# Perceiver block on one core: order of low parts, half products and gate around the last norms, and the value bias

## The chip, the cores and the metric

One NeuronCore of a Trainium2 chip runs the whole block. The metric is device time in microseconds from one launch; the median of three runs is given for the kernel before. TensorE (PE) multiplies, ScalarE (ACT) and VectorE (DVE) work on tiles in SBUF and PSUM, GpSimd (POOL) on tiles in SBUF, and SyncE (SP) issues nearly all DMAs. The engines have queues of their own and meet at semaphores.

## The reference

Two batches of 256 tokens with 256 channels pass three residual steps: cross attention of 16 heads over 4096 context positions with a mask, self attention inside groups of 16 tokens with biases on query, key and value, and an expert layer of 8 experts of which the two best are weighted and summed. All in float32.

```python
x = x + _L0_xattn_ref(_layernorm(x, axis=-1), ctx_1024, ctx_1024, wq, wk, wv, wo, mask)
x = x + _L0_attn_ref(_layernorm(x, axis=-1), Wq, bq, Wk, bk, Wv, bv)     # v = xh @ Wv.T + bv
x = x + _L0_ffn_ref(_layernorm(x, axis=-1), gate_w, gate_up_w, down_w)
# ffn: logits = x @ gate_w; softmax; top 2; per expert h = silu(x@gate) * (x@up); out = h @ down
```

## The kernel before

**Stages.** Sixteen context chunks are projected to keys and values (to about 120 us). Then 256 steps go through 32 heads (batch and head) in pairs: scores, exponential on ACT, mask on POOL or as a bias on PE, values on PE. The steps of batch 1 stand last; in the last of them (`late_steps`) batch 0's output projection and self attention are interleaved. Behind the steps comes batch 1's output projection, its self attention, and then the experts, which take both batches at once.

**High and low parts.** The projections of the context and the experts split each float32 operand into a rounded high part (ACT copies it to float32r) and a low part (the difference). `product` (L1326) multiplies high by high, high by low and low by high. Low parts of the expert weights are made on POOL: `low_up` (L700, 128x2048) and `low_down` (L706, 128x1024). Low parts of activations are made on DVE.

**Expert 0 in halves.** Expert 0's up product is done by batch: `up_half(b, f)` (L1634), four tiles f for each batch b, 12 instructions of 256 columns each. Batch 0's tiles can run while batch 1 is still in self attention.

**Norms.** A norm is statistics and `variance` on DVE, a power on POOL (`rstds`, L584), then two tiles of `norm_tile` (L969) on DVE: float32 from SBUF to SBUF with a mean and an inverse deviation per partition. `norm_batch(n, b)`: n = 1, 3 are the norms before self attention of batch 0 and 1; n = 2, 4 those before the experts. `xn_ready` counts norm tiles: T = 4 from the start, then TB = 2 for each norm. PE transposes them in `turn_first` and `turn_second` (both through L1309).

**PE's order behind the steps** (L1628 to L1664): the last fold, turn_second(0), turn_attn, project_attn(1), gate_logits(0), up_half(0, 0) and (0, 1), turn_first(1), self_project(1, 0) and (1, 1), self_scores(1), self_values(1), up_half(0, 2), turn_weights(1), self_output(1), up_half(0, 3), turn_second(1), then batch 1's halves with gate_logits(1) behind the first.

**POOL's order behind the steps** (L712 to L722): rstds(2), low_up(0, 0), rstds(3), low_up(0, 1), rstds(4), two low_down, then the loop. `low_up` waits only for ACT's high part.

**DVE's order** (L1205 to L1226): norm of batch 0 for the experts, `normalise` (the attention tiles of the last heads, `attn_ready`), low_batch(0), add_attention and statistics of batch 1, read_logits(0), norm_batch(3, 1), self attention of batch 1, norm_batch(4, 1), the half products.

**The value bias** is a third matmul of one row in `self_values` (L1538): a row of ones times `bias_v`, which is loaded once as one row. `copy_values` (L1134) copies the sum from PSUM to SBUF.

**SP.** Inside the loop over the experts, SP waits for `up_split` before it loads the next up weights and for `down_split` before the next down weights (L560 to L566).

Of the kernel before, what the change touches and what calls it, by code (L numbers as in the profile page):

```python
# [24 lines left out]
ALU = mybir.AluOpType  # L25
# [3 lines left out]
P = 128  # L29
B, Q, E, S = 2, 256, 256, 4096  # L30
H, D = 16, 16
NH = B * H
T = B * Q // P
KIN = E // P
# [149 lines left out]
def perceiver_block(nc, x, ctx_in, mask_q, mask_k, wq, wk, wv, wo, sq, bq, sk, bk, sv, bv, gate_w, up_w, down_w, out):  # L184
# [4 lines left out]
    with ExitStack() as ctx:  # L189
        def sb(name, shape, dt=F32):  # L190
            return ctx.enter_context(nc.sbuf_tensor(name, shape, dt))
# [9 lines left out]
        xnT = sb("xnT", [P, KIN, B * Q])  # L201
# [16 lines left out]
        rstd = sb("rstd", [P, T])  # L218
        neg_half = sb("neg_half", [P, T])
        bias_qk = sb("bias_qk", [P, 2, KIN])  # L220
        bias_v = sb("bias_v", [1, E])
        ones_row = sb("ones_row", [1, P])
        group_bias = sb("group_bias", [P, P // GROUP, GROUP])
        w_g = sb("w_g", [P, KIN, NE])
        rank = sb("rank", [P, NE])
# [72 lines left out]
        self_w = V_flat[:, 6144:6144 + 3 * KIN * E].rearrange("p (w a n) -> p w a n", w=3, a=KIN)  # L298
# [3 lines left out]
        def early(first, n):  # L302
# [3 lines left out]
        TB = T // B  # L306
# [6 lines left out]
        v2 = [early(1024, 512).rearrange("p (t e) -> p t e", t=TB),  # L313
              V_flat[:, at + 1024:at + 1536].rearrange("p (t e) -> p t e", t=TB)]
# [16 lines left out]
        BANK = [ps_a[:, 0, 0:512], ps_a[:, 0, 512:1024], ps_a[:, 1, 0:512], ps_a[:, 1, 512:1024],  # L331
                ring[:, 0, :], ring[:, 1, :], ring[:, 2, :], ps_v[:, :]]
# [3 lines left out]
        wv_in, wo_in, small_in = (sem(n) for n in ("wv_in", "wo_in", "small_in"))  # L336
# [53 lines left out]
        def tiles_of(b):  # L390

            return slice(b * TB, (b + 1) * TB)
# [23 lines left out]
        def _(sp):  # L416
# [10 lines left out]
            sp.dma_start(w_o[:], wo).then_inc(wo_in, 16)  # L427
            sp.dma_start(bias_qk[:, 0, :], bq).then_inc(small_in, 16)
            sp.dma_start(bias_qk[:, 1, :], bk).then_inc(small_in, 16)
            sp.dma_start(bias_v[:], bv.rearrange("(o e) -> o e", o=1)).then_inc(small_in, 16)  # L430
            sp.dma_start(w_g[:], gate_w.rearrange("(a p) n -> p a n", p=P)).then_inc(small_in, 16)

            def load_context(c):
# [126 lines left out]
            with sp.Fori(0, NE // 2 - 1) as i:  # L560
                for s in range(2):
                    e = sp.snap(i * 2 + (s + 2))
# [11 lines left out]
        def _(pool):  # L574
# [9 lines left out]
            def rstds(n, tiles):  # L584

                pool.wait_ge(var_ready, n + 1)
                pool.tensor_tensor(rstd[:, tiles], var_eps[:, tiles], neg_half[:, tiles],
                                   ALU.pow).then_inc(rstd_ready, 1)
# [111 lines left out]
            def low_up(base, e):  # L700

                pool.wait_ge(up_high_ready, base + (e + 1))
                pool.tensor_tensor(up_low[:, e % 2], up_sb[:, e % 2], up_high[:, e % 2].bitcast(F32),
                                   ALU.subtract).then_inc(up_split, 1)
# [5 lines left out]
                                   ALU.subtract).then_inc(down_split, 1)  # L710

            rstds(2, tiles_of(0))  # L712
            low_up(0, 0)
            rstds(3, tiles_of(1))
            low_up(0, 1)
            rstds(4, tiles_of(1))
            for e in range(2):
                low_down(0, e)
            with pool.Fori(0, NE // 2 - 1) as i:
# [215 lines left out]
        def _(dve):  # L935
# [8 lines left out]
            def mark(ins):  # L944
                count[0] += 1
                ins.then_inc(dve_own, 1)
# [27 lines left out]
            def norm_batch(n, b):  # L974

                dve.wait_ge(rstd_ready, n + 1)
                for t in range(TB):
                    norm_tile(xn_of[b][:, t, :], TB * b + t)
# [2 lines left out]
            for n in range(NE):  # L981
                ins = dve.memset(rank[:, n:n + 1], float(NE - n))
            mark(ins)
            mark(dve.memset(ones_row[:], 1.0))
            def low_chunk(c):

                dve.wait_ge(ctx_high_ready, c + 1)
# [146 lines left out]
            def copy_values(b):  # L1134

                dve.wait_ge(v2_ps, b + 1)
                dve.tensor_copy(v2[b].rearrange("p t e -> p (t e)"), BANK[0]).then_inc(v2_ready, 1)

            def invert_sums(b):

# [21 lines left out]
            def read_logits(b):  # L1162

                dve.wait_ge(gate_ps, b + 1)
                mark(dve.tensor_copy(lg[:, 7, tiles_of(b), :],
                                     GATE_BANK[b][:, 0:TB * NE].rearrange("p (t n) -> p t n", t=TB)))
# [42 lines left out]
            low_batch(0)  # L1209
            tile_stats(TB, T, add_attention)  # L1210
            variance(tiles_of(1))
            read_logits(0)
            norm_batch(3, 1)
            self_maxima(1)
            copy_values(1)
# [2 lines left out]
            tile_stats(TB, T, add_self_attention)  # L1218
            variance(tiles_of(1))
            norm_batch(4, 1)  # L1220
            for f in range(FT):
                half_product(0, f)
            low_batch(1)
# [79 lines left out]
        def _(pe):  # L1303
# [13 lines left out]
            def turn_second(b):  # L1317

                pe.wait_ge(xn_ready, T + 2 * TB * b + 2 * TB)
                if b:  # L1320
                    pe.wait_ge(x2T_ready, 1)
                else:
                    pe.wait_ge(ring_done, TURN["scores", STEPS - 1, 1] + 1)
                turn_batch(BANK[2], b).then_inc(x2T_ps, 1)
# [204 lines left out]
            def self_values(b):  # L1529

                pe.wait_ge(small_in, 64)
                pe.wait_ge(qk2_ready, 2 * KIN * b + KIN)
                for t in range(TB):
                    out_t = BANK[0][:, t * E:(t + 1) * E]
                    for a in range(KIN):
                        pe.matmul(out_t, xnT[:, a, (TB * b + t) * P:(TB * b + t + 1) * P], self_w[:, 2, a, :],
                                  start=(a == 0), stop=False)
                    ins = pe.matmul(out_t, ones_row[:], bias_v[:], start=False, stop=True)  # L1538
                ins.then_inc(v2_ps, 1)

            def turn_weights(b):
# [7 lines left out]
            def self_output(b):  # L1549

                pe.wait_ge(p2T_ready, b + 1)
                for t in range(TB):
                    ins = pe.matmul(BANK[1][:, t * E:(t + 1) * E], p2T[b][:, t, :], v2[b][:, t, :],
                                    start=True, stop=True)
                ins.then_inc(o2_ps, 1)

            def gate_logits(b):

                pe.wait_ge(x2T_ready, b + 1)
                for t in range(TB):  # L1560
                    cols = slice((TB * b + t) * P, (TB * b + t + 1) * P)
                    for a in range(KIN):
                        ins = pe.matmul(GATE_BANK[b][:, t * NE:(t + 1) * NE], xnT[:, a, cols], w_g[:, a, :],
                                        start=(a == 0), stop=(a == KIN - 1))
                ins.then_inc(gate_ps, 1)
# [63 lines left out]
            turn_second(0)  # L1629
            turn_attn()  # L1630
            project_attn(1)
            gate_logits(0)

            def up_half(b, f):  # L1634

                for m in range(2):
                    for a in range(KIN):
                        col = m * F + f * P
                        ins = product(HALF_BANK[b][f][:, m * TQ:(m + 1) * TQ], up_high[:, 0, a, col:col + P],
                                      up_low[:, 0, a, col:col + P], xnT_high[:, a, columns(b)],  # L1640
                                      xnT_low[:, a, columns(b)], a == 0, a == KIN - 1)
                ins.then_inc(up_ps, 1)
# [7 lines left out]
            self_project(1, 1)  # L1650
            self_scores(1)
            self_values(1)
            up_half(0, 2)
            turn_weights(1)
            self_output(1)
            up_half(0, 3)
            turn_second(1)
            pe.wait_ge(xnT_split, 2)
            for f in range(FT):
# [79 lines left out]
```

## Time and profile before

| | |
|---|---|
| median of 3 runs | 684.13 us (683.33 to 688.29) |
| profiled execution, device time | 682.41 us |
| profiled execution, span from first to last instruction | 680.6 us |
| mean granted TensorE clock in it | 0.975 |
| PE busy | 646.5 us, 95% |
| DVE busy | 472.0 us, 69% |
| POOL busy | 435.0 us, 64% |
| ACT busy | 429.0 us, 63% |

The span is one execution of the program. A busy time is the sum of an engine's instructions; it says nothing on whether others waited for them. The granted clock is a share of TensorE's full speed, 2.4 GHz. A float32 matmul stands in the trace as two instructions and one weight load for each.

### The profile page before, as it was taken

What the parts mean: (1) busy time and instruction counts of PE and PEld (TensorE: products, weight loads), DVE (VectorE), ACT (ScalarE), POOL (GpSimd) and SP (SyncE); (2) the same over time, 40 slices, a digit from 0 to 9 for tenths busy, and PEclk for the clock granted to TensorE, in tenths of its full rate; (3) what the DMA queues carried; (4) which work ended last, traced back from release to release, by engine and by line L of the source; (5) the groups of instructions that cost most, each with busy time, mean ns of one, the idle gap of its engine ahead of it and who ended that gap; (6) DMA issues with size and microseconds to landing.
All of it is one profiled execution on the core that took longest, in us unless ns stands there. A gap on an engine that the chain in (4) does not pass through costs nothing.

```text
span 680.6 us, 14448 instructions
## 1 busy us (share of the span) xinstructions
PE 646.5 (95%) x5702; PEld 431.5 (63%) x5702; DVE 472.0 (69%) x816; ACT 429.0 (63%) x772; POOL 435.0 (64%) x252
## 2 busy tenths in 40 slices
PE   5999899999999999999999999998966699999998
PEld 4888777455555555555555555554645597888888
DVE  5454388888888888888899989986254554444443
ACT  4656343687888788887888887777551354444431
POOL 5455363788988898889888988888553115444410
PEclk9999899899999999999999999999987879999999
DMA  8789978544555455547974996220210103222000
GB/s 321 266 285 303 306 220 218 124 70 87 93 92 77 86 93 92 77 84 110 175 164 80 158 134 85 48 64 1 63 63 0 65 30 107 101 99 95 0 0 32
DMA packets 35119, 77.69 MB, mean 114 GB/s; under 512 B 7153, under 2 KB 17906, under 8 KB 30834
## 3 DMA queue, kind: packets, MB, share of 16 engines
q1 hardware_dynamic: 35058, 76.85, 48.6%
q8 instruction: 42, 0.69, 0.5%
q14 instruction: 19, 0.16, 0.1%
HBM read 55.32 MB, written 21.50 MB: 113 GB/s over the span
## 4 chain that ended last, share of the span: by engine, by line
PE 83%; DVE 4%; DMA 4%; ACT 3%; POOL 2%; SPq 2%; issue 1%; DVEq 0%; POOLq 0%; ACTq 0%
PE ps_v L1450 20%; PE ring L1433 15%; PE ps_a L1391 9%; PE ring L1420 6%; PE ring L1328 4%; PE ring L1329 4%; PE ring L1330 4%; PE ps_a L1328 3%; PE ps_a L1329 3%; PE ps_a L1330 3%; DMA ctx_raw<-ctx_in 3%; PE ps_v L1328 2%; PE ps_v L1330 2%; PE ps_v L1329 2%; PE ps_a L1515 1%
## 5 line engine op out<-in xcount | busy, mean ns | idle before, releaser
L1032 DVE CUSTOM_DVE_ANT_0 xnT<-ps_a,mask_bias 128x1024 bf16<-128x1024 f32 x256 | 310.5, 1222 | 50.7 <-PE ps_a L1391 47.6
L658 POOL TENSOR_TENSOR probs_main<-probs_main,mask_int 128x1024 int32<-128x1024 int32 x110 | 259.6, 2378 | 47.9 <-ACT probs_main L818 47.0
L818 ACT ACTIVATE probs_main<-ring 128x512 f32<-128x512 f32 x424 | 229.2, 596 | 58.0 <-PE ring L1433 48.1
L1391 PE MATMUL ps_a<-kst_late,qst 50*128 50x512 f32 x400 | 142.7, 448 | 0.0
L1433 PE MATMUL ring<-qst,kst_late 50*128 50x256 f32 x782 | 142.6, 304 | 0.0
L1433 PEld LDWEIGHTS ring<-qst,kst_late 50*128 50x128 f32 x782 | 103.0, 185 | 57.7 <-ACT probs_main L818 25.7
L1450 PE MATMUL ps_v<-probs_main,V 128*17 128x256 f32 x1760 | 136.8, 386 | 1.9 <-POOL probs_main L658 1.9
L709 POOL TENSOR_TENSOR down_low<-V,down_high 128x1024 fp32r<-128x1024 f32 x8 | 19.2, 2402 | 75.1 <-ACT down_high L870 75.1
L603 POOL TENSOR_TENSOR ctx_low<-ctx_raw,ctx_high 128x1024 fp32r<-128x1024 f32 x14 | 33.9, 2419 | 46.4 <-ACT ctx_high L737 46.2
L1391 PEld LDWEIGHTS ps_a<-kst_late,qst 50*128 50x128 f32 x400 | 58.4, 185 | 1.9 <-issue 1.1
L1420 PE MATMUL ring<-mask_turned,ident_bf 64*64 64x512 bf16 x494 | 54.2, 402 | 0.9 <-ACT probs_main L818 0.5
L1450 PEld LDWEIGHTS ps_v<-probs_main,V 128*17 128x17 f32 x1760 | 30.7, 95 | 33.6 <-POOL probs_main L658 2.9
L1420 PEld LDWEIGHTS ring<-mask_turned,ident_bf 64*64 64x64 bf16 x494 | 14.8, 103 | 52.8 <-ACT probs_main L818 44.8
L658 POOL TENSOR_TENSOR xn<-xn,mask_int 128x1024 int32<-128x1024 int32 x18 | 42.8, 2376 | 7.0 <-ACT xn L818 6.9
L818 ACT ACTIVATE xn<-ring 128x512 f32<-128x512 f32 x71 | 38.8, 596 | 10.4 <-PE ring L1433 8.7
L1328 PE MATMUL ps_a<-xnT_high,up_high 128*128 128x512 f32 (+1 forms) x100 | 39.3, 393 | 2.9 <-DVE hid_low L1270 1.4
L1433 PE MATMUL ring<-qst,kst_first 50*128 50x256 f32 x208 | 38.5, 309 | 0.8 <-ACT qst L827 0.6
L1391 PE MATMUL ps_a<-kst_first,qst 50*128 50x512 f32 x112 | 39.0, 456 | 0.0
L1329 PE MATMUL ps_a<-xnT_low,up_high 128*128 128x512 f32 (+1 forms) x100 | 38.8, 388 | 0.0
L1330 PE MATMUL ps_a<-xnT_high,up_low 128*128 128x512 f32 (+1 forms) x100 | 38.7, 387 | 0.0
L1433 PEld LDWEIGHTS ring<-qst,kst_first 50*128 50x128 f32 x208 | 27.6, 187 | 16.3 <-ACT probs_main L818 6.1
L1328 PE MATMUL ring<-ctx_high,w_high 128*128 128x512 f32 x64 | 27.9, 437 | 10.3 <-DVE ctx_low L988 7.4
(233 smaller groups left out, 1179.3 us busy)
## 6 DMA issues: line engine op xcount, KB each, us to landing
kst_late<-k_parts SPq DMA_DIRECT2D x150, 128.0 KB, 4.6
k_parts<-kp_main SPq DMA_DIRECT2D x20, 512.0 KB, 4.5
ctx_raw<-ctx_in SPq DMA_DIRECT2D x16, 512.0 KB, 5.8
V<-up_w SPq DMA_DIRECT2D x8, 1024.0 KB, 4.9
k_parts<-kp_odd SPq DMA_DIRECT2D x12, 512.0 KB, 3.9
kst_first<-k_parts SPq DMA_DIRECT2D x42, 128.0 KB, 4.2
V<-down_w SPq DMA_DIRECT2D x8, 512.0 KB, 3.9
o_rows<-w_q SPq DMA_DIRECT2D x12, 256.0 KB, 2.3
```

The source lines that it names most:

```text
L603: pool.tensor_tensor(ctx_low[:, c % 2], ctx_raw[:, c % 2], ctx_high[:, c % 2].bitcast(F32), ALU.subtract).then_inc(ctx_split, 1)
L658: pool.tensor_tensor(tile.bitcast(I32), tile.bitcast(I32), keep, ALU.mult).then_inc(pool_masked, 1)
L709: pool.tensor_tensor(down_low[:, e % 2], down_sb[:, e % 2], down_high[:, e % 2].bitcast(F32), ALU.subtract).then_inc(down_split, 1)
L818: act.activation(probs(g)[:, c * 512:(c + 1) * 512], RING_BANK[ring_slot(TURN["scores", g, c])], ACT.Exp).then_inc(ring_done, 1)
L1032: dve.tensor_tensor_reduce(unused[:, a % 2 * 1024:(a % 2 + 1) * 1024], ps_a[:, a % 2, :], mask_bias[:, t, keys * 1024:(keys + 1) * 1024], ...
L1328: pe.matmul(out, high, to_high, start=start, stop=False)
L1329: pe.matmul(out, high, to_low, start=False, stop=False)
L1330: return pe.matmul(out, low, to_high, start=False, stop=stop)
L1391: ins = pe.matmul(ps_a[:, a % 2, c * 512:(c + 1) * 512], qst[base:base + ROWS, slot, t * P:(t + 1) * P], kst(half)[base:base + ROWS, at:at ...
L1420: pe.matmul(bank[GROUP_ROWS * h:GROUP_ROWS * (h + 1), :], ident_bf[rows, rows], bias[rows, h * 512:(h + 1) * 512], start=True, stop=False, ...
L1433: ins = pe.matmul(bank[:, k * Q:(k + 1) * Q], kst(half)[base:base + ROWS, key:key + P], qst[base:base + ROWS, slot, :], start=not masked, ...
L1450: ins = pe.matmul(ps_v[32 * k:32 * k + D + 1, side * Q:(side + 1) * Q], V[:, n, u * UT + k, :], probs(g)[:, k * Q:(k + 1) * Q], start=(u = ...
```

## The change

The value bias: `bias_v` is loaded onto all 128 partitions by a broadcasting DMA, the third matmul goes, and `copy_values` adds the bias to the PSUM tile. POOL: `low_up(0, 0)` waits for the tiles of norm 2 and for the attention tiles, `low_up(0, 1)` for those of norm 3, and the two `low_down` for those of norm 4. PE: `up_half(0, 2)` moves from ahead of turn_weights(1) to behind self_output(1), and gate_logits(0) from behind project_attn(1) to behind up_half(0, 3). DVE: read_logits(0) moves behind norm_batch(4, 1).

```diff
-        bias_v = sb("bias_v", [1, E])
-        ones_row = sb("ones_row", [1, P])
+        bias_v = sb("bias_v", [P, E])
...
-            sp.dma_start(bias_v[:], bv.rearrange("(o e) -> o e", o=1)).then_inc(small_in, 16)
+            sp.dma_start(bias_v[:], bv.rearrange("(o e) -> o e", o=1).broadcast_to([P, E])).then_inc(small_in, 16)
...
             rstds(2, tiles_of(0))
+            pool.wait_ge(xn_ready, T + 2 * TB)
+            pool.wait_ge(attn_ready, Q // P)
             low_up(0, 0)
             rstds(3, tiles_of(1))
+            pool.wait_ge(xn_ready, T + 3 * TB)
             low_up(0, 1)
             rstds(4, tiles_of(1))
+            pool.wait_ge(xn_ready, T + 4 * TB)
             for e in range(2):
                 low_down(0, e)
...
-            mark(dve.memset(ones_row[:], 1.0))
...
                 dve.wait_ge(v2_ps, b + 1)
-                dve.tensor_copy(v2[b].rearrange("p t e -> p (t e)"), BANK[0]).then_inc(v2_ready, 1)
+                bias = bias_v[:].rearrange("p (o e) -> p o e", o=1).broadcast_to([P, TB, E])
+                dve.tensor_tensor(v2[b], BANK[0].rearrange("p (t e) -> p t e", t=TB), bias, ALU.add).then_inc(v2_ready, 1)
...
             variance(tiles_of(1))
-            read_logits(0)
             norm_batch(3, 1)
...
             norm_batch(4, 1)
+            read_logits(0)
...
                     for a in range(KIN):
-                        pe.matmul(out_t, xnT[:, a, (TB * b + t) * P:(TB * b + t + 1) * P], self_w[:, 2, a, :],
-                                  start=(a == 0), stop=False)
-                    ins = pe.matmul(out_t, ones_row[:], bias_v[:], start=False, stop=True)
+                        ins = pe.matmul(out_t, xnT[:, a, (TB * b + t) * P:(TB * b + t + 1) * P], self_w[:, 2, a, :],
+                                        start=(a == 0), stop=(a == KIN - 1))
...
             project_attn(1)
-            gate_logits(0)
...
             self_values(1)
-            up_half(0, 2)
             turn_weights(1)
             self_output(1)
+            up_half(0, 2)
             up_half(0, 3)
+            gate_logits(0)
             turn_second(1)
```

## Rows read from the trace of the kernel before

**Rows 1.** The page: span, and the chain's shares by engine.

```profile
span 680.6 us, 14448 instructions
...
PE 83%; DVE 4%; DMA 4%; ACT 3%; POOL 2%; SPq 2%; issue 1%; DVEq 0%; POOLq 0%; ACTq 0%
```

**Rows 2.** Timeline of POOL: start, duration, line, operation, tiles, count, [idle before, releaser].

```profile
496.27 2.39 POOL L658 TENSOR_TENSOR probs_main<-probs_main,mask_int 128x1024 int32<-128x1024 int32 x1 [0.48 <-ACT probs_main L818]
...
499.43 4.50 POOL L703 TENSOR_TENSOR up_low<-V,up_high 128x2048 fp32r<-128x2048 f32 x1
...
513.11 4.53 POOL L703 TENSOR_TENSOR up_low<-V,up_high 128x2048 fp32r<-128x2048 f32 x1
...
537.47 2.34 POOL L709 TENSOR_TENSOR down_low<-V,down_high 128x1024 fp32r<-128x1024 f32 x1
```

**Rows 3.** Timeline of DVE, at the start and from 496 us on.

```profile
13.35 1.38 DVE L971 TENSOR_SCALAR xn<-xs,mean_var,rstd 128x256 f32<-128x256 f32 x4 [1.15 <-POOL rstd L587]
...
496.42 0.88 DVE L1153 SCALAR_TENSOR_TENSOR xs<-ps_a,tk,xs 128x256 f32<-128x256 f32 x2 [2.63 <-PE ps_a L1553]
...
499.50 4.90 DVE L971 TENSOR_SCALAR mask_bias<-xs,mean_var,rstd 128x256 f32<-128x256 f32 x2 [0.81 <-POOL rstd L587]
...
513.18 4.93 DVE L971 TENSOR_SCALAR xn<-xs,mean_var,rstd 128x256 f32<-128x256 f32 x2 [0.74 <-POOL rstd L587]
...
531.32 0.69 DVE L1137 COPY V<-ps_a 128x512 f32<-128x512 f32 x1 [2.18 <-PE ps_a L1538]
...
534.76 0.88 DVE L1153 SCALAR_TENSOR_TENSOR xs<-ps_a,tk,xs 128x256 f32<-128x256 f32 x2 [2.68 <-PE ps_a L1553]
...
537.53 2.75 DVE L971 TENSOR_SCALAR xn<-xs,mean_var,rstd 128x256 f32<-128x256 f32 x2 [0.82 <-POOL rstd L587]
...
547.34 0.17 DVE L1165 COPY lg<-ps_a 128x16 f32<-128x16 f32 x1 [2.17 <-PE ps_a L1563]
...
558.78 2.32 DVE L1261 TENSOR_TENSOR wgt<-lg,tk 128x32 f32<-128x32 f32 x1
```

**Rows 4.** Timeline of PE: batch 0's pieces, then batch 1's.

```profile
460.25 1.99 PE L1504 MATMUL ps_a<-w_o,V 128*128 128x256 f32 x8
...
471.56 0.66 PE L1309 MATMUL ps_a<-ident,mask_bias 128*128 128x128 f32 x4
...
475.79 1.99 PE L1515 MATMUL ps_a<-xnT,V 128*128 128x256 f32 x8
...
506.62 3.75 PE L1504 MATMUL ps_a<-w_o,V 128*128 128x256 f32 x8 [0.63 <-ACT V L801]
...
518.17 1.12 PE L1309 MATMUL ps_a<-ident,xn 128*128 128x128 f32 x4 [3.68 <-DVE xn L971]
...
520.06 5.95 PE L1515 MATMUL ps_a<-xnT,V 128*128 128x256 f32 x16 [0.78 <-ACT xnT L881]
...
540.34 1.12 PE L1309 MATMUL ps_a<-ident,xn 128*128 128x128 f32 x4 [4.19 <-DVE xn L971]
...
563.45 0.50 PE L1328 MATMUL ps_a<-xnT_high,up_high 128*128 128x512 f32 x1 [1.45 <-DVE hid_low L1270]
```

**Rows 5.** Stretches: length, busy PE, (others), granted clock, DMA share, GB/s.

```profile
0.00:20.00 20.00, 12.60 (x63) 10.97 (x64) 10.55 (x32) 10.61 (x17) 10.21 (x17) 1.00 0.91 323
...
76.00:80.00 4.00, 2.84 (x24) 1.00 0.99 274
...
82.00:83.00 1.00, 1.00 (x3) 0.50 1.04 406
...
511.38:514.50 3.12, 3.11 (x26) 2.91 (x25) 2.35 (x7) 0.00 (x0) 2.05 (x2) 1.00 0.00 0
...
542.87:551.78 8.91, 8.91 (x42) 8.91 (x42) 3.28 (x12) 5.51 (x11) 0.00 (x0) 0.50 0.33 137
```

**Rows 6.** The chain in order of time: one of four such pairs.

```profile
530.65 0.62 PE ps_a L1538 x2
```

**Rows 7.** Timeline of ACT: the last fold is stored.

```profile
501.16 0.23 ACT L841 ACTIVATE O<-ring 128x68 f32<-128x68 f32 x1 [1.16 <-PE ring L1460]
```

## Prediction

> **What bounds the kernel.** I read the page first: TensorE (PE) carries 83% of the chain that ended last, VectorE (DVE) 4%, GpSimd (POOL) 2% [rows 1]. So most of the kernel is PE work that the change doesn't touch. The change lies where the last attention steps hand over to the expert layer, about 486 to 564 us. There I read the timelines of the engines side by side.
>
> POOL against DVE: the low part of the first up weights runs 499.43 to 503.93, the second 513.11 to 517.64, the first down weights 537.47 to 539.81 [rows 2]. The two normalised tiles of the same moments (L971) take 4.90, 4.93 and 2.75 us and end at 504.40, 518.11 and 540.28, each just behind POOL [rows 3]. At the kernel's start four such tiles took 1.38 us [rows 3]: 0.32 apart, so a pair alone is about 0.73. Each pair's second tile, or both, waited for POOL. PE meanwhile was idle: its transposes came after 3.68 and 4.19 us of nothing [rows 4].
>
> Then the granted clock. After each of these gaps PE works at half speed for a while: project_attn, 8 instructions, takes 3.75 us against 1.99 in batch 0; the 4 transposes 1.12 against 0.66; the 16 of self_project 5.95 where 8 took 1.99 [rows 4]. From 542.87 to 551.78 the clock is 0.50 with PE busy throughout [rows 5]. That is 1.2 of 2.4 GHz.
>
> **Term 1, bias matmuls.** Four pairs of instructions at L1538, two pairs per batch, 0.62 us each on the chain [rows 6]. Batch 0's stand in the PE-bound late steps, and the exponentials and POOL masks behind them follow PE, so its 1.24 moves what comes later by 1.24. Batch 1's 1.24 stands between projection and copy, with nothing beside it. The copy itself (0.69, 512 elements from PSUM, [rows 3]) becomes an addition with one operand more in SBUF. An operation of that kind, L1153, took 0.88 for two both with POOL masking (496.42, the mask runs 496.27 to 498.66) and with POOL idle (534.76) [rows 2, 3], so I cost the addition at 0.69, bounds 0.6 and 0.9.
>
> **Term 2, the first pair of norms and what follows.** From here I walk the chain, before against after. Norm(2) starts at 499.50 - 1.24 = 498.26 and, with POOL waiting, ends at 499.0 instead of 504.40. Not all of that counts: PE has the last fold in front of turn_second, and ScalarE (ACT) stored that fold at 501.16 [rows 7], which moves to 499.92. So the transposes start at about 499.9, 4.5 earlier than 504.4. The attention tiles follow the store by some 0.8 (reciprocal and two products, by DVE rows of like size), so at 500.95 low_up(0,0) begins on POOL and, at 4.53 [rows 2], ends at 505.5: 1.6 later than before. It holds up_half(0,0), and rstds(3) stands behind it in POOL's queue. project_attn began 2.2 after the norm ended; with six transposes at full clock 1.9, so 501.8, and takes 1.99: end 503.8 against 510.37, 6.6 gained.
>
> **Term 3, second pair.** Norm(3) began 2.81 after project_attn ended (513.18 - 510.37). POOL is free 0.35 before its rstd is due (503.8 + 2.05 = 505.85). Norm(3) 506.6 to 507.35 against 518.11: 10.75 gained. low_up(0,1), 4.53 from here, ends by 512, while DVE has nothing to do, as before after 518. The order of PE takes some back: the two up halves wait for low_up's 505.5 and last 3.1 (the stretch 511.38 to 514.50, clock 1.00, [rows 5]), so turn_first(1) starts at 508.6, not 507.4. Against 518.17: 9.6 left. The gate's 8 instructions no longer stand here.
>
> **Term 4, to the values.** Transposes 0.66 for 1.12, self_project 2 x 1.99 for 5.95: its end is 514.0 against 526.01, 12.0 gained. The copy started 5.31 later (531.32); without 1.24 it starts at 518.1, 13.25 gained. Then up_half(0,2), half of 3.1, stood in PE's queue from 531.2 to 532.75 while the copy had ended at 532.01: without it turn_weights gains 0.7. add_self_attention starts at 520.8 against 534.76, 13.95 gained.
>
> **Term 5, third pair.** Norm(4) started 2.77 after that: 523.6 to 524.3, against 540.28. On PE stand two up halves (3.1) and the gate (0.9 at full clock, my estimate from the shapes; 0.8 to 1.4) from 520.8: until 524.8. So the halves fill the idle time but overrun it by 0.5. turn_second(1) starts at 524.8 against 540.34: 15.5 gained, with 0.46 for full clock. DVE now has read_logits and the half products in front of low_batch(1) with less room: 0.25 lost. up_half(1,0) starts 15.75 earlier than 542.87. low_down(0,0), 2.34, now lies beside DVE operations that read one tile from PSUM, which POOL doesn't hold (term 1).
>
> **Term 6, the clock behind it.** From 542.87 to the read of batch 1's logits at 547.34 PE did one half and the gate at half clock, 4.47 us; at full clock about 2.6. 1.85 gained, so 17.6 in all. From there to 563.45, where PE ended its wait for the low part of expert 1's first hidden tile [rows 4], ACT and DVE alternate (two table loads, the gate's chain, and a weight tile of 32 elements that took 2.32 [rows 3], behind the last low_down). PE's own work fits in that with room, so those 16.1 us stay, and the loop over the experts only starts earlier. POOL's first down part is done at 526.6, so the loads that SP issues behind down_split also come earlier.
>
> **Costs.** The bias now arrives 128 times, 131 KB instead of 1, in the first 20 us, in which the queues move 323 GB/s at a DMA share of 0.91 [rows 5]. At that rate it is 0.4 us on context loads that the start waits for; 0 if slack takes it, 1 with its longer issue on SP. I take 0.4. The four waits add instructions only on POOL.
> Then the clock again. PE is thinly used from 498 to 502 and idle from 503.8 to 505.5. The trace shows that 3.7 us of idling isn't needed for a fall: at 76 to 80 PE was busy 2.84 of 4 us, and at 82 the clock stood at 0.50 [rows 5]. So I count one half-speed stretch of project_attn's price, 3.75 - 1.99 = 1.8.
>
> **Sum** -17.6 + 0.4 + 1.8 = -15.4. The profiled execution took 682.41 (its span 680.6 and 1.8 around it), so 667.0. The three runs had a median of 684.13, 1.7 above it; I put 1.0 on: 668.0.
>
> **Rivals.**
> Clock: more falls. It would cost 1.8 at project_attn, 2.0 + 0.5 at self_project, 1.85 at the first half of batch 1, in all 4.5 beyond the one counted: 670 to 673. For it: every one of these places ran at half before. Against: the gaps of 3.7 and 4.2 us (and the norm of 499.50) in front of them shrink to under 2. Chance 0.17.
>
> POOL as the new bound. low_up(0,0) is started by the attention tiles and ends 0.35 before rstd(3) is due. If these tiles come 1 us later than I reckon, rstd(3) is late by 0.65 and turn_first by 1. With two such slips 669 to 672. Chance 0.07.
>
> The stall isn't POOL's. Then norm pairs keep 4.9, 4.9 and 2.75 whatever POOL does, clock falls stay, and only 1.24 + 1.24 + 0.7 is gained: about 681, no difference. Against it: three pairs end within 0.5 us of POOL's three ends, though the waits differ by 2 us. For it, one thing: alone, tiles of L971 come every 0.32 us, hardly faster than L1153's 0.40 from PSUM with the same 256 elements, so nothing shows that L971 draws on a second port. Chance 0.06.
> The Trainium skill (SBUF — State Buffer, Who interferes with whom) says that a VectorE instruction with one SBUF input contends with GpSimd only in a mode that uses both ports. By that rule, if the 0.32 means that this mode isn't on, this rival is the truth and the result 681; if it is on, the whole of terms 2, 3 and 5 holds. The ends in this trace speak for the second.
>
> Slower: PE's clock stays at half from 499 to the experts, because the new order gives PE many short pieces and never a long one. Chain pieces at full clock are 0.66 + 1.99 + 3.1 + 0.66 + 3.98 + 2.8 + 1.0 + 3.1 + 0.66 + 2.6 = 20.6, which double; behind the logits PE's 15 us of work would become about 27 and outlast the 16.1 by 11. -17.6 + 20.6 + 11 = +14: 696. It decides from a loss of 17.6 + 6.8 = 24.4 on. Against: the clock came back in each of the three stretches. Chance 0.03.
>
> **Chances and range.** The forecast itself has 0.67, its own range 663.5 (no fall, no DMA cost) to 670. With clock and POOL rivals the range is 663.5 to 674, which leaves out 0.09 and the tails. A measurement here tells about 1% from no change, 6.8 us: faster, below 677.3, is forecast, clock and POOL rivals, 0.91; within 1% the third, 0.06; slower 0.03.
>
> **What would show it.** L971's six instructions behind 490 us at about 0.41 each; no L1538; project_attn near 2.0 with a clock of 1.00; PE's idle time before L1309 under 1 us; rstd(3) right behind low_up(0,0); and the read of batch 1's logits some 16 to 18 us earlier than 547.34, with the same 16 us from it to the resumed PE. It is wrong if L971 still shows microseconds without POOL beside it, if the clock row is 0.50 where I have 1.00, or if the start (to the last context chunk) grew by more than 1 us.

## The result and the profile after

| | before | changed |
|---|---|---|
| median | 684.95 us (683.33 to 688.29) | 667.92 us (664.18 to 671.51) |
| ratio | | 0.974, 95% interval 0.970 to 0.978 |
| profiled execution, device time / span | 682.41 / 680.6 us | 670.12 / 668.3 us |

The kernel became 17 us faster; 668.0 was forecast. An execution that takes over 1.5% longer than the fastest one of its kernel is left out of the ratios. The page of the changed kernel, its span and the chain's shares:

```profile
span 668.3 us, 14434 instructions
...
PE 84%; DMA 4%; DVE 3%; ACT 3%; POOL 3%; SPq 1%; issue 1%; DVEq 0%; POOLq 0%; ACTq 0%
```

The timeline of POOL, which answers to [rows 2] (start, duration, line, operation, tiles, count):

```profile
503.65 4.52 POOL L702 TENSOR_TENSOR up_low<-V,up_high 128x2048 fp32r<-128x2048 f32 x1 [2.86 <-issue]
...
511.99 4.51 POOL L702 TENSOR_TENSOR up_low<-V,up_high 128x2048 fp32r<-128x2048 f32 x1 [0.85 <-DVE xn L974]
...
527.37 2.35 POOL L708 TENSOR_TENSOR down_low<-V,down_high 128x1024 fp32r<-128x1024 f32 x1 [0.85 <-DVE xn L974]
```

Below, project_attn and self_project stand for batch 1's, norm(2), norm(3) and norm(4) for the three pairs of norm tiles behind 490 us, and "the resumed PE" for PE at the end of its wait for the low part of expert 1's first hidden tile.

The timeline of DVE, which answers to [rows 3]. L971 of before is L974 here, L1153 is L1156, L1137 is L1140, L1165 is L1168, L1261 is L1264:

```profile
500.82 0.73 DVE L974 TENSOR_SCALAR mask_bias<-xs,mean_var,rstd 128x256 f32<-128x256 f32 x2 [0.82 <-POOL rstd L586]
...
503.02 0.49 DVE L1100 TENSOR_TENSOR o_sum<-O,norm 128x128 f32<-128x128 f32 x2
...
511.18 0.73 DVE L974 TENSOR_SCALAR xn<-xs,mean_var,rstd 128x256 f32<-128x256 f32 x2 [0.81 <-POOL rstd L586]
...
520.95 0.69 DVE L1140 TENSOR_TENSOR V<-ps_a,bias_v 128x512 f32<-128x512 f32 x1 [0.74 <-PE ps_a L1539]
...
523.78 0.88 DVE L1156 SCALAR_TENSOR_TENSOR xs<-ps_a,tk,xs 128x256 f32<-128x256 f32 x2 [2.06 <-PE ps_a L1555]
...
526.55 0.74 DVE L974 TENSOR_SCALAR xn<-xs,mean_var,rstd 128x256 f32<-128x256 f32 x2 [0.81 <-POOL rstd L586]
...
528.85 0.68 DVE L1162 TENSOR_TENSOR xnT_low<-ps_a,xnT_high 128x512 fp32r<-128x512 f32 x1
...
533.52 0.17 DVE L1168 COPY lg<-ps_a 128x16 f32<-128x16 f32 x1 [1.63 <-PE ps_a L1565]
...
544.97 2.31 DVE L1264 TENSOR_TENSOR wgt<-lg,tk 128x32 f32<-128x32 f32 x1
```

The norm pairs are down from 4.90, 4.93 and 2.75 us to 0.73, 0.73 and 0.74, and each low part starts behind a pair. The bias addition takes the copy's 0.69. L1162, which reads one tile from PSUM and one from SBUF, takes 0.68 beside the low part that runs 527.37 to 529.72; with POOL idle it took 0.69 in the kernel before (506.23). An operation of this form isn't held. The timeline of PE, which answers to [rows 4] (L1504 is L1507, L1309 is L1312, L1515 is L1518):

```profile
504.62 3.75 PE L1507 MATMUL ps_a<-w_o,V 128*128 128x256 f32 x8 [0.56 <-ACT V L804]
...
511.97 0.66 PE L1312 MATMUL ps_a<-ident,xn 128*128 128x128 f32 x4
...
513.40 3.69 PE L1518 MATMUL ps_a<-xnT,V 128*128 128x256 f32 x16 [0.78 <-ACT xnT L884]
...
527.34 0.66 PE L1312 MATMUL ps_a<-ident,xn 128*128 128x128 f32 x4
...
549.62 0.50 PE L1331 MATMUL ps_a<-xnT_high,up_high 128*128 128x512 f32 x1 [1.80 <-DVE hid_low L1273]
```

The idle 3.68 and 4.19 us in front of the transposes are gone, and self_project takes 3.69 instead of 5.95. project_attn still takes 3.75. Stretches of PE alone (length, busy, granted clock, DMA share, GB/s), which answer to [rows 5]:

```profile
126.00:128.00 2.00, 2.00 (x10) 0.50 0.00 0
...
504.00:506.00 2.00, 1.44 (x4) 0.50 0.00 0
...
516.00:518.00 2.00, 1.10 (x6) 1.00 0.00 0
...
532.00:534.00 2.00, 2.00 (x10) 0.50 1.09 421
...
550.00:552.00 2.00, 2.00 (x8) 0.69 0.34 118
```

So the clock still falls to 1.2 GHz, in four places of this execution. Between 500 and 560 us it is at half for some 17 us in all, against some 27 in the kernel before; the stretch at 124 to 138 is longer here than there (128 to 132).

**How I compare from here.** Spans of single executions carry some microseconds of luck. The start of norm(2), the first pair behind 490 us, lies anywhere from 498.2 to 505.0 in the kernels of this study, apart from one (511.2, below). The clearing of ps_v, behind the last context chunk, lies at 120.72 in the kernel before and at 120.07 in the changed one. What differs is the granted clock between 120 and 140 us, in the kernel before and in the changed one (PE alone):

```profile
120.00:140.00 20.00, 18.82 (x169) 0.91 0.59 107
...
120.00:140.00 20.00, 19.11 (x131) 0.66 0.51 96
```

It costs some 3 us. From the clearing of ps_v to norm(2) it is 378.8 us in the kernel before and 381.8 with the new order alone (0.66), both with the old bias; with the new bias it is 377.4 in the changed kernel with the old order (0.91) and 380.75 in the changed one. Whether the change has a part in it stays open: this half-speed stretch is 3 to 10 us long in the four traces with the old order and 14 to 27 in the ten with the new one, though the order differs only behind 480 us. Therefore I also compare inside a trace: the *hand-over*, from the start of norm(2) to the read of batch 1's logits, and the *tail*, from the start of norm(2) to the end of the span. For the kernel before these are 547.34 - 499.50 = 47.8 and 181.1 us; for the changed one 32.7 and 167.5.

### The profile page after: what moved, and what is told of

It reads as the page before. It is cut to its first block, busy times and chain, and to the rows that moved or that the text cites. A ratio compares the mean times of both kernels' runs of the same rounds, so it can differ in the third digit from the quotient of the medians.

```text
span 668.3 us, 14434 instructions
## 1 busy us (share of the span) xinstructions
PE 642.8 (96%) x5694; PEld 429.2 (64%) x5694; DVE 461.8 (69%) x815; ACT 429.2 (64%) x772; POOL 435.1 (65%) x252
## 4 chain that ended last, share of the span: by engine, by line
PE 84%; DMA 4%; DVE 3%; ACT 3%; POOL 3%; SPq 1%; issue 1%; DVEq 0%; POOLq 0%; ACTq 0%
PE ps_v L1453 20%; PE ring L1436 16%; PE ps_a L1394 10%; PE ring L1423 6%; PE ring L1331 4%; PE ring L1333 4%; PE ring L1332 4%; DMA ctx_raw<-ctx_in 4%; PE ps_a L1331 3%; PE ps_a L1333 3%; PE ps_a L1332 3%; PE ps_v L1331 2%; PE ps_v L1333 2%; PE ps_v L1332 2%; POOL probs_main L657 1%; PE ps_a L1518 1%
## 5 line engine op out<-in xcount | busy, mean ns | idle before, releaser
L1394 PE MATMUL ps_a<-kst_late,qst 50*128 50x512 f32 x400 | 145.2, 455 | 0.0
L602 POOL TENSOR_TENSOR ctx_low<-ctx_raw,ctx_high 128x1024 fp32r<-128x1024 f32 x14 | 33.8, 2417 | 45.7 <-ACT ctx_high L740 45.6
L821 ACT ACTIVATE xn<-ring 128x512 f32<-128x512 f32 x71 | 38.8, 596 | 10.5 <-PE ring L1436 8.9
L1436 PE MATMUL ring<-qst,kst_first 50*128 50x256 f32 x208 | 40.3, 322 | 0.6 <-ACT qst L830 0.6
L1436 PEld LDWEIGHTS ring<-qst,kst_first 50*128 50x128 f32 x208 | 29.3, 198 | 16.1 <-ACT probs_main L821 5.9
L702 POOL TENSOR_TENSOR up_low<-V,up_high 128x2048 fp32r<-128x2048 f32 x8 | 36.7, 4590 | 3.7 <-issue 2.9
```

Source lines behind the costliest of these rows:

```text
L602: pool.tensor_tensor(ctx_low[:, c % 2], ctx_raw[:, c % 2], ctx_high[:, c % 2].bitcast(F32), ALU.subtract).then_inc(ctx_split, 1)
L821: act.activation(probs(g)[:, c * 512:(c + 1) * 512], RING_BANK[ring_slot(TURN["scores", g, c])], ACT.Exp).then_inc(ring_done, 1)
L1394: ins = pe.matmul(ps_a[:, a % 2, c * 512:(c + 1) * 512], qst[base:base + ROWS, slot, t * P:(t + 1) * P], kst(half)[base:base + ROWS, at:at ...
L1436: ins = pe.matmul(bank[:, k * Q:(k + 1) * Q], kst(half)[base:base + ROWS, key:key + P], qst[base:base + ROWS, slot, :], start=not masked, ...
```

## The experiments

The theory: GpSimd's low parts hold the norm tiles, and taking this away is most of the gain; the bias and the order are 2.5 and 0.7; the clock takes back some. The rivals: the tiles are slow of themselves; filling idle time, not the waits, is what pays; the order and the waits need each other.

### Bias alone

The kernel before with the bias part of the change alone. Its main lines:

```diff
-        bias_v = sb("bias_v", [1, E])
+        bias_v = sb("bias_v", [P, E])
...
-            sp.dma_start(bias_v[:], bv.rearrange("(o e) -> o e", o=1)).then_inc(small_in, 16)
+            sp.dma_start(bias_v[:], bv.rearrange("(o e) -> o e", o=1).broadcast_to([P, E])).then_inc(small_in, 16)
...
-                    ins = pe.matmul(out_t, ones_row[:], bias_v[:], start=False, stop=True)
...
-                dve.tensor_copy(v2[b].rearrange("p t e -> p (t e)"), BANK[0]).then_inc(v2_ready, 1)
+                dve.tensor_tensor(v2[b], BANK[0].rearrange("p (t e) -> p t e", t=TB), bias, ALU.add).then_inc(v2_ready, 1)
```

> The kernel before with the bias part alone (load on 128 partitions, no third matmul, addition on DVE). Theory (terms add up): 1.24 us for batch 0 and 1.24 for batch 1, so about 2.5 us faster, minus at most 0.4 for the load at the start; the three stalled norm pairs stay at 4.9, 4.9 and 2.7 us. Rival (the late steps of batch 0 have slack on PE): only 1.2 us. Rival (the broadcast load costs): a start that is longer by 0.4 to 1 us.

Measured: 682.35 us, ratio 0.9956 (0.9927 to 0.9985), 2.7 us in the medians. From DVE's timeline:

```profile
499.97 4.91 DVE L970 TENSOR_SCALAR mask_bias<-xs,mean_var,rstd 128x256 f32<-128x256 f32 x2 [0.82 <-POOL rstd L586]
...
513.66 4.96 DVE L970 TENSOR_SCALAR xn<-xs,mean_var,rstd 128x256 f32<-128x256 f32 x2 [0.73 <-POOL rstd L586]
...
532.46 0.88 DVE L1152 SCALAR_TENSOR_TENSOR xs<-ps_a,tk,xs 128x256 f32<-128x256 f32 x2 [2.49 <-PE ps_a L1551]
```

The norms are stalled as before. In batch 1 it is 7.1 us from the end of self_project (525.35) to add_self_attention at 532.46; before it was 534.76 - 526.01 = 8.75 [rows 3, 4]: 1.6 gained, of which 1.45 lies ahead of the addition (3.86 us from self_project's end instead of 5.31). In batch 0 it is 10.5 us from the first value matmul (489.43) to norm(2), 12.0 before: 1.45 gained. So both batches pay, and the late steps have no slack there.

What the load costs shows only near it. DVE's share of the second context chunk, in the kernel before and in the changed one:

```profile
18.95 1.29 DVE L995 TENSOR_TENSOR kp_odd<-ring,kp_odd 128x512 fp32r<-128x512 f32 x2 [2.10 <-ACT kp_odd L746]
...
19.29 1.29 DVE L997 TENSOR_TENSOR kp_odd<-ring,kp_odd 128x512 fp32r<-128x512 f32 x2 [2.43 <-ACT kp_odd L749]
```

It starts at 18.89 to 18.96 us in the three traces with the old load and at 19.29 to 20.58, median 19.60, in all eleven with the new one: some 0.65 us. Besides the load only a memset of 0.17 us, which is gone, differs in this part of the program. A hundred microseconds later this is in the noise: the clearing of ps_v lies at 119.0 to 121.8 us, in the mean 120.4, in ten traces with the new load (one whose start ran at a lower clock left aside), and at 119.0 to 120.7, in the mean 120.0, in the three with the old one. So the rival of a longer start holds by its size at 19 us, and what of it reaches the end isn't shown.

### Waits alone

```diff
             rstds(2, tiles_of(0))
+            pool.wait_ge(xn_ready, T + 2 * TB)
+            pool.wait_ge(attn_ready, Q // P)
             low_up(0, 0)
             rstds(3, tiles_of(1))
+            pool.wait_ge(xn_ready, T + 3 * TB)
             low_up(0, 1)
             rstds(4, tiles_of(1))
+            pool.wait_ge(xn_ready, T + 4 * TB)
```

> The kernel before with the four waits on GpSimd alone. Theory (the stalls come from GpSimd beside the norm tiles): L971 pairs fall to 0.73 us, which is 4.1 + 4.1 + 1.9, less 1 to 2 us that the last fold and the later low part take back, plus what shorter idle time gives back in clock: 8 to 13 us faster, most of the change. Rival (the norm tiles are slow of themselves): pairs stay near 4.9 us and the time doesn't move.

Measured: 672.89 us, ratio 0.9821 (0.9774 to 0.9868), 12.1 us in the medians. DVE's timeline, then PE's:

```profile
499.24 0.74 DVE L975 TENSOR_SCALAR mask_bias<-xs,mean_var,rstd 128x256 f32<-128x256 f32 x2 [0.82 <-POOL rstd L587]
...
507.66 0.74 DVE L975 TENSOR_SCALAR xn<-xs,mean_var,rstd 128x256 f32<-128x256 f32 x2 [0.74 <-POOL rstd L587]
...
526.24 0.73 DVE L975 TENSOR_SCALAR xn<-xs,mean_var,rstd 128x256 f32<-128x256 f32 x2 [0.82 <-POOL rstd L587]
```

```profile
502.89 1.96 PE L1508 MATMUL ps_a<-w_o,V 128*128 128x256 f32 x8 [0.56 <-ACT V L805]
```

The stall was POOL's: nothing else was touched, and each pair takes 0.73 to 0.74. The rival on which the forecast put 681 (the tiles are slow of themselves) has fallen. The hand-over is 34.3 us, 13.5 less than before.

### Order alone, and bias with order

> The kernel before with the new order alone: gate of batch 0 and up_half(0, 2) behind self_output(1), logits read behind the last norm, no waits, old bias. Theory: turn_weights no longer stands behind up_half(0, 2), 0.7 us; the gate leaves a place where PE waited anyway. 0.5 to 1.5 us faster, with the three norm stalls as before. Rival (filling the idle time keeps the clock up, and that is a main part of the gain): the stretch behind the last norm no longer runs at 0.50 and 3 us or more are gained by the order alone.

```diff
             project_attn(1)
-            gate_logits(0)
...
-            up_half(0, 2)
             turn_weights(1)
             self_output(1)
+            up_half(0, 2)
             up_half(0, 3)
+            gate_logits(0)
```

These are the lines moved on PE; read_logits(0) is moved on DVE as in the change.

> The changed kernel without the four waits: bias and order only. Theory (parts add up): the sum of the two kernels with one part each, 3 to 4.5 us faster than before; norm pairs 4.9, 4.9 and 2.7 us again. Rival (the parts need each other): more than 6 us faster, or no gain.

This is the changed kernel without its four waits.

Measured: order alone 683.22 us, ratio 0.9977 (0.9945 to 1.0009); bias and order 684.84 us, 0.9972 (0.9935 to 1.0008). Neither is clear of no change. Order alone, DVE's timeline:

```profile
534.21 0.88 DVE L1153 SCALAR_TENSOR_TENSOR xs<-ps_a,tk,xs 128x256 f32<-128x256 f32 x2 [2.06 <-PE ps_a L1553]
...
536.98 2.78 DVE L971 TENSOR_SCALAR xn<-xs,mean_var,rstd 128x256 f32<-128x256 f32 x2 [0.81 <-POOL rstd L587]
```

From the end of self_project (526.09) to 534.21 it is 8.1 us, 0.6 less than before. Bias and order, PE's timeline:

```profile
520.60 6.18 PE L1514 MATMUL ps_a<-xnT,V 128*128 128x256 f32 x16 [0.78 <-ACT xnT L880]
```

Its end, 526.78, to add_self_attention at 533.47 is 6.7 us, 2.06 less than before: the 1.6 of the bias and the 0.6 of the order, nearly. So in these single traces the local gains add up.

The times don't show it. For both parts together 3 to 4.5 us were expected, and the medians give 0.2 (the means 1.5); the rival that two parts bring nothing without the waits isn't refuted by them. The clock is a part of the reason. In the 25 executions of the kernel before that stand beside these runs, 0.01 more of mean granted clock goes with 4.0 us less. The mean clock is 0.967 with both parts, 0.969 with the bias alone and before, and 0.975 with the order alone. By my estimate from these figures the lower clock took 0.9 us from bias and order together, and the higher one gave the order alone 2.3 us, more than its whole 1.8. The rest of the difference stays open. With the stalls in place self_project took 5.95, 5.24, 5.22 and 6.18 us in the four traces, so how long PE runs at half behind the long idle time differs between executions.

The order alone also answers the rival that filling idle time is what pays: the hand-over was 45.6 us, 2.2 less than before, and from 541 to 551, behind the last norm, the clock stood at 0.50 as before.

### The changed kernel with the old order

> The changed kernel with the old order (gate of batch 0 behind project_attn(1), up_half(0, 2) ahead of turn_weights(1), logits read early): bias and waits only. Theory (0.7 us for turn_weights, and the gate's move is worth nothing): 0.5 to 1.5 us slower than the changed kernel. Rival (the order keeps the clock up behind the last norm): 2 us slower or more, with up_half(1, 0) at half speed.

The edit is the last diff turned round. Measured: 671.20 us, ratio 0.9787 (0.9748 to 0.9825), beside 670.23 and 0.9775 (0.9731 to 0.9819) of the changed kernel on the same chip. 1 us, as the theory had it, but inside the intervals. The hand-over was 35.9 us against 30.9, with the clock at 0.74 in both stretches from 500 to 540. The tail lost less, 169.1 against 165.8, because the fall behind the resumed PE didn't come (117.2 us from there to the end instead of 118.7).

### First low part without its wait for the attention tiles

```diff
             pool.wait_ge(xn_ready, T + 2 * TB)
-            pool.wait_ge(attn_ready, Q // P)
             low_up(0, 0)
```

> The changed kernel without the wait of the first low part for the attention tiles. Theory (a DVE addition or product with two tiles in SBUF is held by GpSimd too): the low part starts about 2 us earlier, 0.1 us behind the norm pair, and the two products of normalise (L1100, 0.49 us for both) end only with it, some 3 us later than now; add_attention is 2 to 3 us later, the whole 1 to 3 us slower than the changed kernel. Rival (only the norm tiles are held): L1100 stays at 0.49 and the whole is the same or up to 1 us faster, since up_half(0, 0) starts earlier.

Measured: 671.09 us, ratio 0.9801 (0.9736 to 0.9866), which isn't clear of the changed kernel's; tail 170.4 us, 2.9 more than the changed kernel's. POOL's timeline, then DVE's:

```profile
500.60 4.50 POOL L702 TENSOR_TENSOR up_low<-V,up_high 128x2048 fp32r<-128x2048 f32 x1 [0.85 <-DVE mask_bias L973]
```

```profile
501.98 3.47 DVE L1099 TENSOR_TENSOR o_sum<-O,norm 128x128 f32<-128x128 f32 x2
...
505.37 0.68 DVE L1161 TENSOR_TENSOR xnT_low<-ps_a,xnT_high 128x512 fp32r<-128x512 f32 x1
```

The two products read both tiles from SBUF. Beside low_up (500.60 to 505.10) they take 3.47 us instead of 0.49. The operation behind them, with one tile from PSUM, takes 0.68, but it starts when low_up has ended; that it isn't held is shown by L1162 beside low_down in the changed kernel. So not only the norm tiles are held. The wait for attn_ready starts low_up 2 us later, and without it add_self_attention comes 3.0 us later behind norm(2) (25.9 instead of 23.0).

The Trainium skill (SBUF — State Buffer, Who interferes with whom) states just this for two SBUF inputs against a GpSimd operation that reads SBUF; here 3.47 against 0.49 agrees.

### The tile of expert weights

```diff
-            for e in range(2):
-                low_down(0, e)
+            low_down(0, 0)
+            pool.wait_ge(wgt_ready, 1)
+            low_down(0, 1)
```

with `wgt_ready` raised by L1264.

> The changed kernel, in which low_down(0, 1) also waits for the tile of expert weights (L1264, 32 elements per partition, 2.31 us beside low_down). Theory (it is held by low_down): it falls to about 0.2 us, the first hidden tile of expert 1 starts 2.1 us earlier, PE's idle time of 1.7 to 2 us in front of it goes, and with it perhaps the half clock behind it: 1.7 to 3.5 us faster than the changed kernel. Rival (the operation is slow of itself, by its strided output): it stays at 2.3 us and the whole is 0.1 to 0.5 us slower.

Measured: 668.38 us, ratio 0.9779 (0.9703 to 0.9856), no faster than the changed kernel; 1.7 to 3.5 us were expected. DVE's timeline:

```profile
546.36 0.22 DVE L1266 TENSOR_TENSOR wgt<-lg,tk 128x32 f32<-128x32 f32 x1
...
548.39 0.70 DVE L1274 TENSOR_TENSOR ps_a<-V,ps_a 128x512 f32<-128x512 f32 x1 [1.82 <-ACT V L927]
```

The cause was right: 0.22 instead of 2.31. What it would bring was not. The first hidden tile now waits 1.82 us for ACT, which has two weight copies of 1.05 and 1.91 us in front of its gate tile. From the logits to the resumed PE (550.50) it is 15.6 instead of 16.1 us. One wait had covered another.

### ACT's order as well

The last kernel, and on ACT:

```diff
                     act.activation(hid_high[:, e % 2, f, :], gate, ACT.Copy).then_inc(hid_high_ready, 1)
+                    if f == 0 and e < NE - 1:
+                        high_up(base, e + 1)
...
-                    high_up(i * 2, j + 2)
                     gates(i * 2, j + 1)
```

> The changed kernel with low_down(0, 1) behind the expert weights, and on ACT high_up of the next expert behind the first gate tile instead of ahead of it. Theory (with the weight tile free, ACT's 2048-element copy of 1.91 us holds the first hidden tile): from the read of batch 1's logits to the resumed PE it is 14 us or less instead of 16.1 (15.6 with the weight tile alone), PE's wait of 1.3 to 1.8 us in front of the fourth up tile goes; 1.3 to 2 us faster than the changed kernel, if the loop over the experts doesn't wait for the later low part. Rival (the loop waits): up of the next expert is late by some part of 2 us in each of six rounds, and it is 2 us slower or more.

Measured: 665.49 us in the median of six, 664.63 without the profiled one, ratio 0.9694 (0.9650 to 0.9738), against 670.23 and 0.9775 (0.9731 to 0.9819) of the changed kernel on the same chip. The profiled execution (span 673.4) had a start at a lower clock; from 519 us on it is at full clock, and only what lies behind its start is read here. DVE's timeline:

```profile
553.68 0.22 DVE L1267 TENSOR_TENSOR wgt<-lg,tk 128x32 f32<-128x32 f32 x1
...
554.14 0.70 DVE L1275 TENSOR_TENSOR ps_a<-V,ps_a 128x512 f32<-128x512 f32 x1 [0.24 <-DVE wgt L1267]
```

and PE's, the first down product:

```profile
559.12 0.28 PE L1335 MATMUL ring<-down_high,hid_high 128*128 128x256 f32 x1
```

From the logits (542.23) to it 16.9 us, against 19.0 in the kernel before (566.34 - 547.34) and 20.5 in the changed one (553.98 - 533.52, with a fall of the clock inside). PE shows no wait there or in the expert loop, and from the first down product to the end it is 114.3 us as in the changed kernel (668.3 - 553.98), so the rival that the loop waits for the later low part has fallen. I had expected a stop of PE at 14 us or less; it doesn't stop at all. The trace accounts for 3.6 us of the 4.7 between the medians (tail 162.2 against 165.8). This is the best version of the study, some 20 us below the kernel before; against the changed kernel the intervals just overlap.

### The clock

> The changed kernel once more, unaltered, as the one that the other three are compared with. Theory: 0.974 of before, 666 to 669 us; the falls of the clock in the hand-over stand in other places than in its first trace, since nothing in the program fixes them. Rival (the falls belong to the program): project_attn(1) takes 3.75 us, and the stretch behind turn_second(1) stands at half speed, as in the first trace.

The changed kernel again: 670.23 us. PE's timeline and one stretch:

```profile
504.28 3.54 PE L1507 MATMUL ps_a<-w_o,V 128*128 128x256 f32 x8 [0.57 <-ACT V L804]
```

```profile
520.00:540.00 20.00, 15.67 (x111) 1.00 0.22 80
```

project_attn is slow again, but the stretch behind turn_second(1) is at 1.00 here and was at 0.50 before: the first fall comes back, this one doesn't. The one behind the resumed PE comes back too (118.7 us from there to the end). The hand-over is 30.9 instead of 32.7 us.

> The changed kernel with 38 small matmuls of identity by identity that compute nothing used, in four places where PE waits: 8 ahead of the last fold, 6 and 8 around turn_attn, 16 behind turn_second(1). Theory (the clock falls because PE is thinly used before): project_attn(1) runs at 1.00 in about 2 us instead of 3.75 at 0.50, and up_half(1, 0) with the gate in 2.6 us instead of 3.9; 2 to 3 us faster than the changed kernel. Rival (the fall has another cause than idle time): the two stretches stay at 0.50 and the fillers cost up to 1 us.

> Both of the last two edits together: fillers, and low_down(0, 1) behind the expert weights. Theory: the gains add up, 4 to 6 us faster than the changed kernel, around 662 us. Rival (what is gained ahead of the experts is lost to a fall of the clock at another place): as fast as the better one of the two.

> The last kernel with the 38 small matmuls that compute nothing used. Theory: no fall of the clock between 500 and 560 us, project_attn(1) at about 1.95 us; 3 to 6 us faster than the changed kernel. Rival (the median is set by the falls of the clock at 124 to 138 us, which differ from execution to execution): no more than 2 us faster than the changed kernel in the median, though the hand-over itself is shorter.

The fillers, which compute nothing used:

```diff
+            def keep_busy(bank, n):
+                for _ in range(n):
+                    pe.matmul(bank[:, 0:P], ident_r[:], ident_r[:], start=True, stop=True)
+
+            keep_busy(BANK[0], 8)
             fold_o(PAIRS - 1)
             turn_second(0)
+            keep_busy(BANK[0], 6)
             turn_attn()
+            keep_busy(BANK[0], 8)
             project_attn(1)
...
             turn_second(1)
+            keep_busy(BANK[0], 16)
```

Measured on the changed kernel: 667.72 us (0.9744, 0.9682 to 0.9806). With the wait for the expert weights: 667.07 (0.9761, 0.9700 to 0.9823). With ACT's order too: 667.75 (0.9724, 0.9684 to 0.9764). Expected were 2 to 3, 4 to 6 and 3 to 6 us less than the changed kernel. Against its two medians, 667.92 and 670.23, the first two are 0.2 to 2.5 and 0.9 to 3.2 less; the third, on the same chip as 670.23, is 2.5 less. So the last two missed, and for the first no gain is shown. PE's timeline of the first, then three of its stretches:

```profile
503.58 1.11 PE L1633 MATMUL ps_a<-ident_r 128*128 128x128 f32 x8
...
507.69 1.94 PE L1507 MATMUL ps_a<-w_o,V 128*128 128x256 f32 x8
511.36 0.39 PE L1331 MATMUL ring<-xnT_high,up_high 128*128 128x256 f32 x1 [1.73 <-POOL up_low L702]
```

```profile
500.00:520.00 20.00, 16.41 (x132) 1.00 0.15 52
520.00:540.00 20.00, 17.22 (x130) 1.00 0.22 81
540.00:560.00 20.00, 17.91 (x100) 1.00 0.23 79
```

In all three kernels with fillers project_attn takes 1.94 us and 500 to 560 is at 1.00; of the seven traces with the waits or most of them and no filler, six have it at 3.5 to 3.75 and one (waits alone) at 1.96. So a busier PE in front of it kept the clock in all three, and the hand-over is 30.6 us. Yet the medians hardly move: only 0.7 of the 1.8 us lies on the path (next section), against the second trace of the changed kernel the hand-over is 0.3 us shorter, and the clock at the start adds or takes more than that. The version with ACT's order was even faster without fillers (665.49), though the intervals overlap, so I don't recommend them.

## Why the prediction was right, and where not

**The stall (terms 2, 3, 5).** As forecast: pairs of 0.73, shown by the waits alone, 12.1 of the 17 us. The rival that the stall isn't POOL's fell. Its one argument, that tiles 0.32 us apart show no second port at work, was true and proved nothing: the tiles are held all the same. The Trainium skill (SBUF — State Buffer, Who interferes with whom) makes it depend on the mode whether a tile with one SBUF input is held. No run here shows the mode of L971, and its 0.32 us didn't tell it.

**Walk by walk.** From the start of norm(2), forecast without the fall, then the changed kernel, then the one with fillers: project_attn starts after 3.5, 3.8, 3.9; norm(3) after 8.3, 10.4, 8.6; self_project after 11.7, 12.6, 11.9; add_self_attention after 22.5, 23.0, 22.3; the logits after 31.5, 32.7, 30.6 us. With the fillers, where the clock stayed at 1.00, the walk is right to 0.9 us; in the changed kernel norm(3) is 2.1 us later than the walk without a fall. It was too long in three small sizes: self_project 3.69 us for my 3.98; the gate and the halves overran norm(4) by 0.05 us (527.34 against 527.29), not 0.5; the bias matmuls were worth 1.45 us a batch, not 1.24.

**POOL's margin.** low_up(0, 0) ends 7.35 us after the start of norm(2), forecast 7.2, and rstd(3) wasn't held; that rival didn't occur. That low_up holds the up halves, and these turn_first(1), is shown with the fillers: PE waits 1.73 us for it in front of the halves. In the changed kernel it can't be told, since the slower project_attn ends when low_up does (508.37 and 508.17).

**The cost of a fall.** I had counted one, at project_attn's price of 1.8. The place was right and the price wrong. Between the changed kernel and the one with fillers norm(3) starts 1.75 us earlier, self_project only 0.7: PE had to wait for low_up and run the halves anyway, and these cover the rest. The walk had this slack in it (project_attn done at 503.8, the halves at 505.5), so by its own figures a fall there should have cost about 0.1 and not 1.8. In exchange falls came in three more places, of which I had named one. That one, behind turn_second(1), cost 1.4 us of the 1.8 between the two hand-overs (9.7 against 8.3 us from add_self_attention to the logits), where I had 1.85. The others were behind the resumed PE (118.7 us to the end instead of 117.1 [rows 1, 4], 1.6) and at 124 to 138.

**Behind the logits (term 6).** 16.1 us before and after, as said. But "PE's own work fits in that with room" missed that more room is more idle time: PE waited 1.80 us instead of 1.45, and the clock fell behind it. Over the twelve traces with this wait it is so: where PE waited 1.77 to 1.81 us (six traces) the clock fell in five, all but the one with fillers; where it waited 1.29 to 1.57 (six traces) in none. That the wait is the cause is argued, not tested by itself.

**The bias load.** I took 0.4. At 19 us the start is later by 0.35 to 1.6, in the median 0.65; by the clearing of ps_v the means lie 0.4 apart within a spread of 2.7. So the sign is right, and what reaches the end is neither confirmed nor refuted.

**The sum.** Profiled execution against profiled execution it is 12.3 us: 15.1 in the hand-over, less 1.5 behind it, less 1.3 in front of it, where the bias gained 1.45 and the clearing of ps_v came 0.65 earlier, but the lower clock at 124 to 138 took some 3.4. I forecast 15.4, out of 17.6 in the hand-over less 0.4 and 1.8. For the profiled execution that made 667.0; it took 670.12. The medians differ by 17.0, where 668.0 lay 16.1 below the 684.13 known then; the 1.0 put on top of 667.0 came from the distance of that median to the profiled execution, and from no mechanism. That 668.0 meets 667.92 so closely is luck: the same kernel gave 670.23 later.

## What to carry to other kernels

Where an operation on VectorE takes microseconds and ends with one on GpSimd, let the GpSimd operation wait for it, even if it then lies in front of what needs its result; look as well at products of two SBUF tiles in the same stretch. Before you free a wait, look at what the next engine does in that time: freeing the expert weights gave 0.5 us of 2.1 until ACT's order was changed too. Where the clock falls from execution to execution, compare landmarks inside the traces and not only spans.

## What was not expected of the hardware

A tile of 32 elements per partition took 2.31 us beside a subtraction on GpSimd and 0.22 without it. The granted clock can stand at 0.50 with PE busy throughout: from 126 to 128 us here, in a stretch of some 13. What starts and ends such a stretch stays open; PE was idle for parts of 120 to 122 in both kernels, but behind it the kernel before stood at half for 3 to 4 us and the changed one for some 13. Filling PE's gaps at the start was not tried.
